# Graph network kernel, recurrent pass: last step's messages gathered early and parked in DRAM, and a new order of VectorE's work

**Trace summary.** How to read it: one execution, slowest core, us unless ns; L and a number is a source line. 1 busy time by engine, 2 the same in 40 slices (tenths; PEclk the granted TensorE clock), 3 DMA queues, 4 the chain that set the end, 5 groups by cost and what they waited for, 6 DMA issues and landing times. The chain is left out here.

```text
span 9013.8 us, 103898 instructions
## 1 busy us (share of the span) xinstructions
PE 4996.8 (55%) x19115; PEld 3416.6 (38%) x19115; DVE 4954.5 (55%) x18195; ACT 2964.6 (33%) x6054; POOL 5082.6 (56%) x5084
## 2 busy tenths in 40 slices
PE   6545551009666444444433843830089988888664
PEld 5444440006566333333433532520045544433332
DVE  3756661004577221224557337359967777878755
ACT  3022220001355101113420100148856655555422
POOL 0035554767677776776776556555566632221577
PEclk9977775555677555555555555555599999999887
DMA  7133342222588111117741231235556654454322
GB/s 212 37 120 116 116 116 89 53 54 78 135 202 197 29 22 20 22 27 194 164 112 43 70 105 44 69 122 191 187 180 204 201 172 159 158 158 140 116 74 63
DMA packets 773325, 1030.43 MB, mean 114 GB/s; under 512 B 214814, under 2 KB 417523, under 8 KB 772294
## 3 DMA queue, kind: packets, MB, share of 16 engines
q1 hardware_dynamic: 549558, 766.04, 26.9%
q0 software_dynamic: 138560, 158.70, 9.8%
q10 hardware_dynamic: 84944, 103.00, 3.6%
HBM read 567.39 MB, written 472.53 MB: 115 GB/s over the span
## 5 line engine op out<-in xcount | busy, mean ns | idle before, releaser
L1012 PE MATMUL pass_sum_ps<-pass_sums,pass_carry 1*128 1x129 f32 (+2 forms) x1960 | 739.8, 479 | 47.7 <-ACT pass_sums L1028 47.7
L999 PE MATMUL pass_sum_ps<-pass_scaled,pass_same 128*128 128x136 f32 (+1 forms) x784 | 278.4, 474 | 870.9 <-DVE pass_carry L983 697.8
L1028 ACT COPY pass_sums<-pass_sum_ps 128x129 f32<-128x129 f32 (+2 forms) x980 | 241.4, 246 | 1561.6 <-PE pass_sum_ps L1012 1535.7
L999 PE MATMUL pass_sum_ps<-pass_rowbuf,pass_same 128*128 128x129 f32 (+1 forms) x1176 | 420.2, 475 | 430.0 <-DMA pass_rowbuf<-hid_a,pass_stage_gather 286.4
L2487 PE MATMUL pass_gate_ps<-pass_node_h,w_hid 128*128 128x512 f32 x1176 | 613.6, 648 | 42.2 <-ACT pass_new L2520 42.2
L481 PE MATMUL pass_look_ps<-pass_hist_sb,pass_oh_t 98*125 98x256 f32 x1600 | 444.9, 427 | 342.3 <-DVE pass_junk_lo L525 341.9
L1298 ACT ACTIVATE pass_x_sb<-pass_y,pass_ln_shift,pass_ln_rstd 128x128 f32<-128x128 f32 x1176 | 482.5, 480 | 443.6 <-POOL pass_ln_shift L1290 437.7
L2708 POOL DMA_INDIRECT pass_msgs<-h,slot_ref x392 | 406.6, 1037 | 321.7 <-PE pass_turn_ps L1245 165.1
L1012 PEld LDWEIGHTS pass_sum_ps<-pass_sums,pass_carry 1*128 1x128 f32 x1960 | 487.6, 308 | 242.5 <-issue 118.8
L579 POOL DMA_INDIRECT rec_dst<-pass_rec_stage,pass_place x200 | 238.6, 1193 | 588.0 <-issue 316.0
L934 POOL DMA_INDIRECT agg_dst<-pass_sums,pass_stage_scatter x392 | 409.7, 1045 | 267.7 <-issue 138.3
(11 more groups left out here) (285 smaller groups left out, 15305.2 us busy)
## 6 DMA issues: line engine op xcount, KB each, us to landing
h<-pass_rows_out SPq DMA_DIRECT2D x294, 256.0 KB
pass_agg<-agg_dst SPq DMA_DIRECT2D x196, 272.0 KB
pass_xin<-in_x_dram SPq DMA_DIRECT2D x196, 256.0 KB
x<-pass_x_sb ACTq DMA_DIRECT2D x196, 256.0 KB
pass_xin<-x SPq DMA_DIRECT2D x196, 256.0 KB
pass_rows_in<-x SPq DMA_DIRECT2D x196, 256.0 KB
h_turned<-pass_node_new SPq DMA_DIRECT2D x196, 256.0 KB
pass_node_h<-h_turned SPq DMA_DIRECT2D x196, 256.0 KB
```

Of the source, the lines that this page charges most:

```text
L999: nc.tensor.matmul(sum_ps[:, u, 0:wide], same[:, half, u, :], scaled[:, half, u, 0:wide], start=True, stop=False)
L1012: ins = nc.tensor.matmul(sum_ps[:, u, 0:wide], carry[0:1, half, u, :], prev, start=False, stop=True)
L1028: ins = nc.scalar.copy(sums[:, half, u, 0:wide], sum_ps[:, u, 0:wide])
```

**Old kernel.**

| | kernel before |
|---|---|
| profiled execution | 9015.5 us |
| its span | 9013.8 us |
| PE busy | 4996.8 us (55%) |
| DVE (VectorE) busy | 4954.5 us (55%) |
| ACT (ScalarE) busy | 2964.6 us (33%) |
| POOL (GpSimd) busy | 5082.6 us (56%) |
| L2708, the gathers of messages | x392, 406.6 us, 1037 ns each |
| L2605, `gated` on VectorE | in all 441 tiles |
| DMA moved | 1030.43 MB, mean 114 GB/s |

**Task.**

```python
def _L3_gnn_ref(x, edge_index, edge_weight, W, w_ih, w_hh, b_ih, b_hh):
    h = x
    for i in range(3):
        m = h @ W[i]
        msg = edge_weight[:, None] * m[src]
        agg = jax.ops.segment_sum(msg, dst, num_segments=n_nodes)
        h = _gru_cell(agg, h, w_ih, w_hh, b_ih, b_hh)
    return h
# _gru_cell: r, z = sigmoid(...), n = tanh(gi_n + r * gh_n), (1 - z) * n + z * h
x = _layernorm(x + _L3_gnn_ref(x, edge_index, ...), axis=-1)
```

**Modification.** It does four things. The number of step 2 node tiles inside step 1 falls from 80 to 60, so 38 instead of 18 stand between step 1 and the last slot tiles. The gathers of the last step are issued one tile per time from the end of step 1 on, into three of the six message buffers; SyncE stores each gathered tile to a DRAM tensor (`msgs_ahead`) and loads it back into one of the other three buffers when its slot tile comes near. The semaphores of the two writers of output rows (ScalarE's copy, VectorE's residual add) are separated. In VectorE's loop `gated` and `pre` of the current tile move ahead of `skip`, `moments`, `scale_msgs` and `averages`.

```diff
-    early = 80
+    early = 60
...
+    ahead = g.dram("msgs_ahead", [EP, D])
+    HALF = MSGS // 2
...
+        last_cells = [i for i in cells if i.final]
+        msgs_there = Line(g, "msgs_there", [i for i in cells if not i.final], MSGS, 16 * NJ, "pool_dma")
+        ahead_there = Line(g, "msgs_ahead", last_cells, HALF, 16 * NJ, "pool_dma")
+        ahead_stored = Line(g, "msgs_parked", last_cells, HALF, 16, "dma")
+        ahead_back = Line(g, "msgs_back", last_cells, HALF, 16, "dma")
...
+        copied_out, skipped = Line(g, "rows_copied_out", kept), Line(g, "skip_added", normed)
...
+        def out_there(item):
+
+            return skipped if item.final else copied_out
...
+        def msgs_of(item):
+
+            if item.final:
+                return msgs[:, HALF + item.t % HALF]
+            return msgs[:, msgs_there.at(item) % MSGS]
+
+        def half_free(eng, half, k):
+
+            if k < HALF:
+                place = max(p for p in range(len(msgs_there.items)) if p % MSGS == half * HALF + k)
+                a_turned.this(eng, msgs_there.items[place])
...
+        last_kept = [max(k for k, i in enumerate(kept) if i.step == s) for s in range(2)]
+        fetch_time, time = {}, -4
+        for p, item in enumerate(cells):
+            if item.final:
+                time += 1
+            elif p >= MSGS:
+                time = max(time, cells[p - MSGS].n + 1)
+            if item.step and item.t == 0:
+                time = max(time, kept[last_kept[item.step - 1]].n + 5)
+            fetch_time.setdefault(time, []).append(item)
...
+                def park(time):
+                    for item in fetch_time.get(time, []):
+                        if item.final:
+                            ahead_there.this(sp, item)
+                            ahead_stored.inc(sp.dma_start(rows_of_slot(ahead, item), flat(msgs[:, item.t % HALF])), item)
+
+                def load_msgs(item):
+                    if item is None or not (item.slot and item.final):
+                        return
+                    half_free(sp, 1, item.t)
+                    if item.t >= HALF:
+                        a_turned.back(sp, item, HALF)
+                    ahead_stored.this(sp, item)
+                    ahead_back.inc(sp.dma_start(flat(msgs_of(item)), rows_of_slot(ahead, item)), item)
...
                     load_state(at(time + 4))
                     load_rows(at(time), 2)
+                    park(time - 1)
+                    load_msgs(at(time + 4))
...
-                        a_turned.inc(turn(g, turn_ps[:, 1], msgs[:, msgs_there.at(item) % MSGS]), item)
+                        a_turned.inc(turn(g, turn_ps[:, 1], msgs_of(item)), item)
...
-                    out_there.back(pe, item, 2)
+                    if item.n >= 2:
+                        out_there(order[item.n - 2]).this(pe, order[item.n - 2])
...
-                    msgs_there.this(v, item)
-                    rows = msgs[:, msgs_there.at(item) % MSGS]
+                    (ahead_back if item.final else msgs_there).this(v, item)
+                    rows = msgs_of(item)
...
                     diff(at(time - 1))
                     sum_msgs(at(time + 1))
                     mix(at(time - 1))
-                    skip(at(time - 3))
                     spreads(at(time - 4))
                     add(at(time - 1))
+                    gated(at(time))
+                    pre(at(time))
+                    skip(at(time - 3))
                     moments(at(time - 3))
                     scale_msgs(at(time + 2))
                     averages(at(time - 3))
-                    gated(at(time))
-                    pre(at(time))
...
+                    if item.final:
+                        half_free(pool, 0, item.t)
+                        ahead_stored.back(pool, item, HALF)
+                        there, to = ahead_there, msgs[:, item.t % HALF]
+                    else:
+                        a_turned.back(pool, item, MSGS)
+                        there, to = msgs_there, msgs_of(item)
                     for j in range(NJ):
                         idx = (dst.other_i if item.step == 0 else slots.ref)[:, slots.column(item.t * NJ + j)]
-                        msgs_there.inc(pool.indirect_dma_start(
-                            out=msgs[:, p % MSGS, j, :], out_offset=None, in_=h[item.step],
+                        there.inc(pool.indirect_dma_start(
+                            out=to[:, j, :], out_offset=None, in_=h[item.step],
                             in_offset=bass.IndirectOffsetOnAxis(ap=idx, axis=0)), item, 16)
```

More of the change, by code:

```diff
@@ L2307, in gru_pass @@
         back_ps = ps("back_ps", [P, 2, 512])
-        msgs_there = Line(g, "msgs_there", cells, MSGS, 16 * NJ, "pool_dma")
+        last_cells = [i for i in cells if i.final]
[3 more added lines that the diff above has]
+        ahead_back = Line(g, "msgs_back", last_cells, HALF, 16, "dma")
         slot_x_there = Line(g, "slot_x_there", [i for i in cells if i.step == 0], SLOT_IN, 16 * NJ, "pool_dma")
@@ L2322, in gru_pass @@
             "msgs_scaled", "a_turned", "a_summed", "i_product", "pre_there")]
-        r_prod, z_prod, n_prod, r_there, z_there, gated_there, new_there, diff_there, mixed_there, h_there, back, \
-            out_there = [Line(g, n, order) for n in (
+        r_prod, z_prod, n_prod, r_there, z_there, gated_there, new_there, diff_there, mixed_there, h_there, back = [Line(g, n, order) for n in (
                 "r_product", "z_product", "n_product", "r_there", "z_there", "gated_there", "new_there", "diff_there",
-                "mixed_there", "h_new_there", "back_there", "out_there")]
+                "mixed_there", "h_new_there", "back_there")]
+        copied_out, skipped = Line(g, "rows_copied_out", kept), Line(g, "skip_added", normed)
         stats_there, mv_there, var_there, out_scaled = [Line(g, n, normed) for n in (
@@ L2404, in load_rows @@
                             before = rows_in_items[p - IN]
-                            (out_there if before.final else h_turned).this(sp, before)
+                            (skipped if before.final else h_turned).this(sp, before)
                         rows_there.inc(sp.dma_start(flat(residual(item)), rows_of(g.x3, item)), item)
@@ L2409, in load_rows @@
                         if before.final:
-                            out_there.this(sp, before)
+                            skipped.this(sp, before)
                         else:
@@ L2430, in keep_rows @@
                     if item is not None and not item.final:
-                        out_there.this(sp, item)
+                        copied_out.this(sp, item)
                         if not item.slot and item.t == TILES - 1:
@@ L2550, in outs @@
                     row_buf_free(act, item)
-                    out_there.inc(nc.scalar.copy(row_buf(item), back_ps[:, item.n % 2]), item)
+                    copied_out.inc(nc.scalar.copy(row_buf(item), back_ps[:, item.n % 2]), item)
                 def scales(time):
@@ L2650, in skip @@
                     row_buf_free(v, item)
-                    out_there.inc(nc.vector.tensor_tensor(row_buf(item), flat(residual(item)), back_ps[:, item.n % 2],
+                    skipped.inc(nc.vector.tensor_tensor(row_buf(item), flat(residual(item)), back_ps[:, item.n % 2],
                                                           ALU.add), item)
@@ L2656, in moments @@
                         return
-                    out_there.this(v, item)
+                    skipped.this(v, item)
                     s = stats_there.at(item) % 4
@@ L2701, in fetch @@
                 def fetch(item):
-                    p = msgs_there.at(item)
                     if item.t == 0 and item.step:
                         rows_stored.upto(pool, kept[last_kept[item.step - 1]])
-                    a_turned.back(pool, item, MSGS)
+                    if item.final:
[5 more added lines that the diff above has]
+                        there, to = msgs_there, msgs_of(item)
                     for j in range(NJ):
                         idx = (dst.other_i if item.step == 0 else slots.ref)[:, slots.column(item.t * NJ + j)]
-                        msgs_there.inc(pool.indirect_dma_start(
-                            out=msgs[:, p % MSGS, j, :], out_offset=None, in_=h[item.step],
+                        there.inc(pool.indirect_dma_start(
+                            out=to[:, j, :], out_offset=None, in_=h[item.step],
                             in_offset=bass.IndirectOffsetOnAxis(ap=idx, axis=0)), item, 16)
@@ L2743, in put @@
                             oob_is_err=False).then_inc(placed.sem, 16)
[L2745 to L2752, removed]
                 put_any = False
@@ L2766, in gru_pass @@
         placed.up(16 * CH)
-        for line in (msgs_there, slot_x_there, slot_x_stored, slot_x_back, rows_there, node_h_there, goes_on_there,
```

(3 more changed lines are left out.)

**After the run.** Run time went up by 0.55%.

The changed kernel takes 9072.28 us (median of five runs, 9070.02 to 9084.3) against 9027.16 us before (median of five, 9014.32 to 9035.26). The ratio is 1.0055 with a 95% interval of 1.004 to 1.007: it is slower by about half a per cent.

The account below looks back on a forecast made before the run. GpSimd was taken to limit the last slot tiles, VectorE once gathers leave, and TensorE to cap step 1's gain. 9015 - 120 - 70 = 8825, with new semaphores and a rough gather start 8835 us; range 8740 to 8940.

Parts of the forecast that it names:

- The step that failed: In step 1, `gated` and `pre` first let residual add and statistics fill VectorE's tanh wait; step 0 has none of this work.
- The last slot tiles: Without gathers GpSimd needs 6.2 us a slot tile, VectorE becomes the limit at 7.4; 390 us in all, 180 saved.
- The early gathers: Gathers moved to 38 node tiles: slot tiles save 180 us, node tiles lose 155, step 1 saves 97; net about 120.
- The danger that was named: SyncE waits in order for every gather; 38 node tiles run at 12.5 us instead of 6.6, adding 225 us: 9060 us.
- The early gate: In step 1, filling VectorE's tanh wait gains about 0.35 us a tile, stopped by TensorE; 207 tiles give 70 us.

**Why the prediction was wrong.**

The forecast was 8835 us, a gain of 120 us from the early, parked gathers and of 70 us from the new order of VectorE's work. The kernel became slower by 45 us.

**The main cause.** In the new order VectorE weights the messages of the tile two ahead (`scale_msgs`) only after it has passed `gated` and `pre` of the current tile. These wait for TensorE's last products of that tile, and TensorE needs the weighted messages as soon as it has finished them. So each slot tile puts the two engines in series. With only the weighting moved ahead of `gated` the changed kernel took 8868.9 us instead of 9072.3: this one line costs 203 us, more than both halves of the change give. Without the fault the change is worth 158 us (8868.9 against 9027.0 before), where 190 were forecast.

**The step that failed.** The forecast said that with `gated` and `pre` first the residual add and the statistics fill VectorE's wait for the tanh, and that step 0 has none of this work; it took 70 us off for that. The same new order put alone on the kernel before, with the gathers as they were, took 9082.1 us, a loss of 55. The forecast passed over the third piece that moved with them, the weighting, which another engine waits for and which every step has. In step 0, where TensorE was busy 99.5% of the time before (6700 to 7100 us), each slot tile got a TensorE wait of 0.73 us, and the stretch went from 670 to 701 us. A row of the waits view of before, 7500 to 8200 us in step 1, told who needs the weighting (who waited for whom, us in total, times, longest):

```profile
PE pass_turn_ps L1245 <- DVE pass_msgs L2581: 63.8, 30, 2.2
```

It did not tell the price. In the changed kernel it is 87.9 us in 32 waits, and with the weighting first still 69.6 in 35.

**Where the 203 us lie.** By stretches, between the changed kernel and the one with the weighting first: step 0 31 us, step 1 59 (with a granted clock of 0.93 against 0.96 from 7500 to 8200 us), last slot tiles 126. That is 216 us; in the profiled executions a later start of the pass and a longer tail took some 15 of them back. There are two parts. With the weighting right behind `pre`, but ahead of the residual add and the statistics, the kernel took 8948.1 us; step 0 and step 1 kept their losses (step 1 all but 4 us), and the slot tiles lost theirs. So the place behind `gated` and `pre` costs about 79 us, in steps 0 and 1, and the residual add and the statistics ahead of it about another 124 us, in the last slot tiles.

**The last slot tiles.** The forecast took VectorE as the next limit once the gathers are gone, 7.1 us of work and 7.4 us a tile. Measured were 10.24 us, with VectorE busy two thirds of the time. With the weighting first a late slot tile took 7.12 us and VectorE was busy 97% of the time, so the size was right and the missing chain was the error. About half of the 3 us lost are TensorE's wait; the other half came from the clock, which fell to a mean of 0.83 with 2.44 us of idling in each tile and stayed at 0.99 with 0.94 us. The Trainium skill says in TensorE: Matmul & The Clock Gate, section A second HAM failure mode: psum-queue depth-cycling, that frequent short idle spells of TensorE between groups of matmuls can make its clock swing between the two levels, which costs throughput. The trace agrees: the four transposes behind the wait take 1.12 us against 0.66.

**The early gathers.** The sum of this term was right, in part by luck. With the old order of VectorE's work and the gathers parked the kernel took 8909.0 us, 118 us less than before; 120 were forecast. But its parts were off and made up for each other: step 1 shorter by 109 us (forecast 97), the middle longer by 116 (155), the slot tiles shorter by 122 (180). What the forecast said of the new kernel held: 386 us for the 49 slot tiles (390) and 236 for the 38 node tiles between (250). What it took for the kernel before did not: it put 11.6 us, read in a late stretch, on all 49 slot tiles, where the first dozen took 7.7 and the mean was 10.4, and it put 5.2 us, for which it named no row, on the 18 node tiles between, which took 6.7. The danger that was named, SyncE waiting in order for every gather while these node tiles slow to 12.5 us each, did not come; they took 6.2. The 26 MB through DRAM show no cost in these sums.

**The early gate.** Without the misplaced weighting the forecast of a gain was right, but too high: 50 us on the kernel before (8976.9 us) and 40 us on top of the parked gathers (8909.0 to 8868.9), where 70 were forecast, all in step 1. Of these 40 only 26 lie in step 1; most of the rest lies in the last slot tiles. On the kernel before a tile of step 1 became 0.19 us shorter instead of 0.35. The wait for the tanh was not filled in every tile: only step 2 tiles have a residual add and statistics, 60 of the 207 in step 1 of the changed kernel. From 7500 to 8200 us VectorE waited 146 times for the tanh with the old order and the gathers parked (118.0 us), and 102 times with `gated` and `pre` early and the weighting first (81.8 us). Each wait that was left was as long as before, 0.8 us.

**What to carry to other kernels.**

When work in an engine's in-order loop is put behind an instruction that waits for another engine, sort each piece by who waits for it. Only what nobody waits for soon may stand behind the wait; a piece that feeds the very engine that is waited for closes a loop and puts the two in series, even when it feeds a tile two places ahead. After such a reorder, look first at a stretch where nothing should change: step 0 showed the fault here without any of the change's other effects.

When a limit is taken away, the next one may be a chain across engines and not the next busiest engine. Here it was the chain with the weighting last (10.24 us a tile) and VectorE with the weighting first (7.12). Add up one tile's chain by the timeline before you put the busy time of an engine in the sum.

Check a sum by its parts. A cost a tile that is read in one stretch need not hold for the whole phase: 11.6 us a tile was right for the late slot tiles and wrong for the first dozen.

**What the hardware showed.**

A wait of TensorE can cost twice. In the late slot tiles, idling of 2.44 us in each tile of 10.24 us came with a granted clock of 0.83, and a tile's matmuls took 7.8 us; idling of 0.94 us in each tile of 7.21 us left the clock at 0.99 and the same matmuls took 6.2 us. A wait shorter by 1.5 us was worth 3.0 us a tile. In step 0 the same kind of wait, 0.73 us in some 14 us, left the clock at 1.00.

VectorE starts nothing behind a waiting instruction: it idled 2.79 us before `gated` in each late slot tile while the weighting behind it stood ready, its messages requested 20.9 us, two tiles, earlier. The Trainium skill says the same in TensorE: Matmul & The Clock Gate, section Architectural detail, where ScalarE's and VectorE's queues are called strictly first in, first out.
